# A decoder layer on one core: feed-forward blocks regrouped, four output buffers, and the second placing ahead of the third expert tile

### What does this kernel compute?

```python
x = layernorm(x + attn(x))             # one head: softmax(Q K^T / 16) V, W4
# post-LN transformer layer, 16 heads of 16, inside it:
h = ln(mha(x, ctx) @ ... + x)          # cross-attention, 375 keys
h = ln(mha(h, h) @ ... + h)            # self-attention, 112 keys
h = ln(gelu(h @ fi_w + fi_b) @ fo_w + fo_b + h)   # 256 -> 1024 -> 256
x = layernorm(x + h)
# experts:
scores = x @ centroids.T; expert = argmax(scores)
alpha  = sigmoid(sum(x * centroids[expert]))
y = x + relu(ln(x)*gamma_e + beta_e @ W1e.T + b1e) @ W2e.T + b2e   # e = expert of the token
x = layernorm(x + (alpha * y + (1 - alpha) * x))
```

### What was edited?

FEED makes block 0 a group of its own and pairs the others, so that the last group is blocks 5 and 6. ORDER is written anew for it, from the first words to the last. The normalised output rows of a tile lie in one of four buffers (SENT) and no longer in one of two. After the last stage of ORDER, VectorE does `place_rest` and `name_parts` (slots of the rows that did not fit, and the experts of their parts) ahead of the load-dependent `normalise_tile(2)`, `normalise_tile(3)` follows at once, and in the loop `finish_tile(t - 1)` comes after `add_tile(t)` and `base_tile(t + 1)`, except for the last tile. GpSimd scatters four of the seven blocks' spare rows, then does tile 0's deviation, the parameters' gather and the first part's gather, then the other three blocks and the second part.

```diff
-FEED = [(0, 1), (2, 3), (4, 5), (6,)]
+FEED = [(0,), (1, 2), (3, 4), (5, 6)]
...
+SENT = 4
...
-    "pv*2 sx f2 f1 sy zf zn rk f1 sc zx f1*2 rk sb sc zb al f2 zf rk zb al sx zn f2 zb zx al f1 sc zf f1 room rk al f2 zx zn sc zf en rk en "
-    "zb zx al ei sc zb first ei first rk first*6 zn first*2 al tot first*6 ")
...
+    "cm*2 qk ex cm*2 pv*2 sv sh sx zf sx f2 tk zx al ex f1 qk cm*2 zf f1 qk cm tk cm ex*2 sh sy zb tk ex tk ex zn ex*3 zx sb pv*2 f1 sc zb f1 "
+    "zn sy sx sb sc f2 rk sx zf f2 zx zf f1 sc rk zx al*2 zb zn*2 f1 sc f1 zb rk*2 al*2 f1 room f2 zf en f2 zb zn zx en zf ei zn sc first*2 "
+    "zx first sc first rk al ei zb first rk first*2 al first*2 tot first*7 ")
...
-        ys = at_late(2 * D, 4624).rearrange("p (r d) -> p r d", r=2)
+        ys = at_late(SENT * D, 4624).rearrange("p (r d) -> p r d", r=SENT)
...
             def finish_tile(j):
                 dve.wait_ge(t_rstd, j + 1)
-                if j >= 2:
-                    dve.wait_ge(y_sent[j % 2], 16 * (j // 2))
-                v.tensor_scalar(ys[:, j % 2], ...
+                if j >= SENT:
+                    dve.wait_ge(y_sent[j % SENT], 16 * (j // SENT))
+                v.tensor_scalar(ys[:, j % SENT], ...
...
+            place_rest()
+            name_parts()
             normalise_tile(EARLY)
-            place_rest()
             gain_tile(EARLY)
-            name_parts()
+            normalise_tile(EARLY + 1)
...
-                for j, step in ((t, rows_tile), (t + 1, gain_tile), (t + 2, normalise_tile), (t - 1, finish_tile), (t, add_tile), (t + 1, base_tile)):
+                for j, step in ((t, rows_tile), (t + 1, gain_tile), (t + 2, normalise_tile), (t - 1 if t == E else -1, finish_tile), (t, add_tile), (t + 1, base_tile),
+                                (t - 1 if t != E else -1, finish_tile)):
...
-            for t in range(E + 1):
-                if t:
-                    send(t - 1)
-                if 0 < t < E:
-                    inverse_deviation(N_NORM + t, 128, t_stats, t_rstd, t, eps=2)
-                for b in ((0, 1, 2, 3, 4, 5), (6,))[t] if t < 2 else ():
...
-                if t == 0:
-                    inverse_deviation(N_NORM + t, 128, t_stats, t_rstd, t, eps=2)
-                    pool.wait_ge(more_placed, 3)
-                if t == 1:
-                    gather_params(0)
-                    gather_part(0, 0)
-                if 1 <= t < SUBS:
+            pool.wait_ge(more_placed, 2)
+            for b in range(4):
+                scatter_more(b)
+            inverse_deviation(N_NORM, 128, t_stats, t_rstd, 0, eps=2)
+            pool.wait_ge(more_placed, 3)
+            gather_params(0)
+            gather_part(0, 0)
+            for b in range(4, BLOCKS):
+                scatter_more(b)
+            gather_part(0, 1)
+            for t in range(1, E + 1):
+                send(t - 1)
+                if t < E:
+                    inverse_deviation(N_NORM + t, 128, t_stats, t_rstd, t, eps=2)
+                if 2 <= t < SUBS:
                     gather_part(0, t)
```

More of the change, by code:

```diff
@@ L251, in decoder_layer @@
         hiddenT = take(FC * KEPT_BLOCKS * BLOCK).rearrange("p (f n) -> p f n", f=FC)
-        zero = arena[:, top[0] - 2 * XW:top[0]].rearrange("p (r w) -> p r w", r=2)
+        zero = arena[:, top[0] - SENT * XW:top[0]].rearrange("p (r w) -> p r w", r=SENT)
         pairs = hiddenT.rearrange("p f n -> p (f n)")[:, 0:8 * C * S]
         QTa, KTa = [pairs[:, t * 4 * C * S:(t + 1) * 4 * C * S].rearrange("p (r c s) -> p r c s", r=2, c=C) for t in range(2)]
-        assert 8 * C * S + 2 * XW <= FC * KEPT_BLOCKS * BLOCK
+        assert 8 * C * S + SENT * XW <= FC * KEPT_BLOCKS * BLOCK
         moved_rows = take(2 * D).rearrange("p (r d) -> p r d", r=2)
@@ L379, in decoder_layer @@
         x1_moved, rows_moved = [[sem(f"{name}_moved{u}") for u in range(B)] for name in ("x1", "rows")]
-        y_sent = (sem("y_sent0"), sem("y_sent1"))
+        y_sent = [sem(f"y_sent{i}") for i in range(SENT)]
         tile_in = [sem(f"tile_in{i}") for i in range(4)]
@@ L533, in _ @@
                     for t in range(TILES):
-                        sp.dma_start(tile_rows(t), zero[:, t % 2]).then_inc(zero_in, 16)
+                        sp.dma_start(tile_rows(t), zero[:, t % SENT]).then_inc(zero_in, 16)
                 if 3 <= u < 5:
@@ L584, in _ @@
                     load_tile(t)
-            for t in (E - 1, E):
-                sp.wait_ge(y_sent[t % 2], 16 * (t // 2 + 1))
+            for t in range(E + 1 - SENT, E + 1):
+                sp.wait_ge(y_sent[t % SENT], 16 * (t // SENT + 1))
         @block.tensor
@@ L1356, in finish_tile @@
                 dve.wait_ge(t_rstd, j + 1)
-                if j >= 2:
-                    dve.wait_ge(y_sent[j % 2], 16 * (j // 2))
-                v.tensor_scalar(ys[:, j % 2], yrow[:, j % 2], meanvar[:, (N_NORM + j) % NR, 0:1], rstd[:, (N_NORM + j) % NR], ALU.subtract, ALU.mult)\
+                if j >= SENT:
+                    dve.wait_ge(y_sent[j % SENT], 16 * (j // SENT))
+                v.tensor_scalar(ys[:, j % SENT], yrow[:, j % 2], meanvar[:, (N_NORM + j) % NR, 0:1], rstd[:, (N_NORM + j) % NR], ALU.subtract, ALU.mult)\
                     .then_inc(t_y_ready, 1)
@@ L1373, in _ @@
             for t in range(EARLY - 1, E + 2):
-                for j, step in ((t, rows_tile), (t + 1, gain_tile), (t + 2, normalise_tile), (t - 1, finish_tile), (t, add_tile), (t + 1, base_tile)):
+                for j, step in ((t, rows_tile), (t + 1, gain_tile), (t + 2, normalise_tile), (t - 1 if t == E else -1, finish_tile), (t, add_tile), (t + 1, base_tile),
+                                (t - 1 if t != E else -1, finish_tile)):
                     if t == 5 and step == add_tile:
                         used = parts_used(dve)
-                    if 0 <= j <= E and (j, step) != (EARLY, gain_tile) and not (step == rows_tile and mixed(j) is None):
+                    if 0 <= j <= E and (j, step) not in ((EARLY, gain_tile), (EARLY + 1, normalise_tile)) and not (step == rows_tile and mixed(j) is None):
                         step(j)
@@ L1542, in _ @@
             g.tensor_copy(xrows[:, :, TOKEN], token[:, :]).then_inc(setup, 1)
-            g.iota(zero[:, :, TOKEN], pattern=[[128, 2]], base=B * S, channel_multiplier=1,
+            g.iota(zero[:, :, TOKEN], pattern=[[128, SENT]], base=B * S, channel_multiplier=1,
                    allow_small_or_imprecise_dtypes=True).then_inc(setup, 1)
@@ L1625, in send @@
                 pool.wait_ge(t_y_ready, j + 1)
-                if j >= 2:
-                    pool.wait_ge(y_sent[j % 2], 16 * (j // 2))
+                if j >= SENT:
+                    pool.wait_ge(y_sent[j % SENT], 16 * (j // SENT))
                 g.indirect_dma_start(out=out, out_offset=bass.IndirectOffsetOnAxis(ap=tile_token[:, j:j + 1], axis=0),
-                                     in_=ys[:, j % 2], in_offset=None, bounds_check=B * S + 255).then_inc(y_sent[j % 2], 16)
+                                     in_=ys[:, j % SENT], in_offset=None, bounds_check=B * S + 128 * SENT - 1).then_inc(y_sent[j % SENT], 16)
             def gather_params(m):
@@ L1644, in gather_part, with scatter_more @@
                                      bounds_check=E * 128 - 1).then_inc(part_in[k], 16)
+            def scatter_more(b):
+                g.indirect_dma_start(out=x_more, out_offset=bass.IndirectOffsetOnAxis(ap=token_slot2[:, b:b + 1], axis=0),
+                                     in_=xrows[:, b], in_offset=None, bounds_check=(MIXED + B) * 128 - 1).then_inc(more_scattered, 16)
             used = None
-            for t in range(E + 1):
-                if t:
-                    send(t - 1)
-                if 0 < t < E:
-                    inverse_deviation(N_NORM + t, 128, t_stats, t_rstd, t, eps=2)
-                for b in ((0, 1, 2, 3, 4, 5), (6,))[t] if t < 2 else ():
[L1653 to L1656, removed]
-                if t == 0:
-                    inverse_deviation(N_NORM + t, 128, t_stats, t_rstd, t, eps=2)
-                    pool.wait_ge(more_placed, 3)
-                if t == 1:
-                    gather_params(0)
-                    gather_part(0, 0)
-                if 1 <= t < SUBS:
+            pool.wait_ge(more_placed, 2)
[11 more added lines that the diff above has]
+                if t < E:
+                    inverse_deviation(N_NORM + t, 128, t_stats, t_rstd, t, eps=2)
+                if 2 <= t < SUBS:
                     gather_part(0, t)
@@ L1688, in _ @@
                     send(t)
-                    further.callback(pool.wait_ge, y_sent[t % 2], 16 * (t // 2 + 1))
+                    further.callback(pool.wait_ge, y_sent[t % SENT], 16 * (t // SENT + 1))
 def kernel(**inputs):
@@ L1737 @@
     x_more = nc.dram_tensor("x_more", ((MIXED + B) * 128, XW), F32, kind="Internal").ap()
-    out = nc.dram_tensor("out", (B * S + 256, D), F32, kind="ExternalOutput").ap()
```

(1 more changed line is left out.)

### What does the profiler show before the change?

One profiled execution on the slowest core, in us unless ns is written; L12 is line 12 of the kernel. 1 busy time (PEld: TensorE's weight loads), 2 busy tenths in 40 slices (PEclk: granted clock), 3 DMA queues, 4 the chain that ended last, 5 costly groups with the idle time before them and its releaser, 6 DMA issues.

```text
span 377.9 us, 10072 instructions
## 1 busy us (share of the span) xinstructions
PE 356.2 (94%) x4096; PEld 292.7 (77%) x4096; DVE 270.4 (72%) x767; ACT 153.5 (41%) x335; POOL 118.4 (31%) x221
## 2 busy tenths in 40 slices
PE   8999989999999998999999999999998799998992
PEld 7878677778778777787877888877897799897571
DVE  6278688698897997968979667788777645533531
ACT  1421445534454354366543663655222242223130
POOL 5142205204022032050300252435346417752331
PEclk9999999999999999999999999999999699999998
DMA  7960711304012021070000000795461463599300
GB/s 233 353 199 3 224 43 22 106 3 118 9 43 83 2 74 55 2 290 6 3 26 2 4 12 3 285 421 212 177 283 44 155 221 144 156 404 424 158 16 33
DMA packets 13441, 47.72 MB, mean 126 GB/s; under 512 B 1984, under 2 KB 7840, under 8 KB 11472
## 3 DMA queue, kind: packets, MB, share of 16 engines
q1 hardware_dynamic: 11424, 34.42, 26.2%
q0 software_dynamic: 1824, 12.35, 8.3%
q10 hardware_dynamic: 144, 0.26, 0.2%
HBM read 40.29 MB, written 4.91 MB: 120 GB/s over the span
## 4 chain that ended last, share of the span: by engine, by line
PE 69%; DVE 10%; DMA 8%; POOL 5%; issue 5%; ACT 2%; SPq 1%; POOLq 0%; DVEq 0%
PE banks L630 11%; PE banks L839 7%; PE banks L849 6%; PE banks L806 6%; PE banks L826 6%; PE banks L616 6%; DMA arena<-moe,part_row 5%; DVE arena L1167 5%; PE banks L623 4%; PE banks L784 4%; PE banks L689 2%; ACT arena L1448 2%; PE banks L812 2%; PE banks L636 2%; DMA arena<-weights 2%
## 5 line engine op out<-in xcount | busy, mean ns | idle before, releaser
L1167 DVE TENSOR_REDUCE arena<-banks 112x2 f32<-112x750 f32 (+1 forms) x128 | 77.4, 658 | 14.6 <-PE banks L790 10.7
L1448 ACT ACTIVATE arena<-banks 125x896 f32<-125x896 f32 (+2 forms) x80 | 57.3, 766 | 44.2 <-PE banks L812 40.4
L630 PE MATMUL banks<-arena 128*112 128x256 f32 (+2 forms) x220 | 56.3, 386 | 1.2 <-ACT arena L1448 0.6
L1551 POOL TENSOR_TENSOR vareps<-meanvar,scal 128x1 f32<-128x1 f32 (+1 forms) x46 | 10.5, 229 | 143.9 <-DVE meanvar L1035 136.7
L630 PEld LDWEIGHTS banks<-arena 128*112 128x112 f32 (+2 forms) x220 | 37.4, 183 | 10.4 <-ACT arena L1448 1.6
L1495 ACT ACTIVATE arena<-banks,consts 128x128 f32<-128x128 f32 x64 | 18.3, 369 | 41.3 <-PE banks L644 41.3
L644 PE MATMUL banks<-arena 128*128 128x128 f32 x256 | 32.8, 288 | 2.3 <-issue 2.0
L644 PEld LDWEIGHTS banks<-arena 128*128 128x128 f32 x256 | 31.7, 202 | 3.7 <-issue 3.6
L806 PE MATMUL banks<-arena 32*125 32x112 f32 x768 | 29.2, 281 | 2.4 <-ACT arena L1448 2.0
L806 PEld LDWEIGHTS banks<-arena 32*125 32x125 f32 x768 | 24.0, 183 | 8.4 <-DVE arena L1167 2.8
L655 PE MATMUL banks<-arena 128*128 128x256 f32 x128 | 29.0, 379 | 0.0
(11 more groups left out here) (191 smaller groups left out, 599.5 us busy)
## 6 DMA issues: line engine op xcount, KB each, us to landing
arena<-moe SPq DMA_DIRECT2D x8, 2048.0 KB, 7.9
arena<-ctxT SPq DMA_DIRECT2D x8, 375.0 KB, 3.6
x_slots<-arena SPq DMA_DIRECT2D x8, 130.0 KB, 2.6
arena<-x_slots SPq DMA_DIRECT2D x8, 130.0 KB, 2.2
arena<-weights SPq DMA_DIRECT2D x2, 512.0 KB, 6.6
arena<-rows SPq DMA_DIRECT2D x1, 1024.0 KB, 11.9
arena<-weights SPq DMA_DIRECT2D x1, 1024.0 KB, 5.3
arena<-fi SPq DMA_DIRECT2D x2, 512.0 KB, 4.1
```

What stands on the lines that cost most here:

```text
L630: last = mm(dst[0:rows, 0:D], src[:, k], w[:, k], start=k == 0, stop=k == C - 1)
L1167: last = v.tensor_reduce(negmax[0:S, n // 2 % 2, kind, at:at + 2 * HD + 1:2 * HD], half_scores(visit, half)[0:S, :, read], AX.X, ALU.max, ...
L1448: a.activation(probsT[0:used, lo:hi, n % RT, 2 * half:2 * half + 2], half_scores(visit, half)[0:used, :, lo * S:hi * S].rearrange("p j (b ...
```

### What were the times without the change?

| what | value |
|---|---|
| time, median of 3 | 380.64 us (379.79 to 380.71) |
| the profiled execution | 379.76 us, span 377.9 us |
| TensorE busy | 356.2 us (94%) |
| VectorE busy | 270.4 us (72%) |
| ScalarE busy | 153.5 us (41%) |
| GpSimd busy | 118.4 us (31%) |
| DMA in the chain that ended last | 8% of the span |
| TensorE in that chain | 69% of the span |

### Faster or slower?

Change in run time: -1.2%.

| | time, us |
|---|---|
| before, median of 5 | 380.64 (379.79 to 381.12) |
| changed, median of 5 | 376.14 (375.09 to 378.60) |
| ratio | 0.9882, 95% interval 0.9851 to 0.9912 |
| profiled execution of the changed kernel | 378.60, span 376.9 |

What follows compares the result with a forecast made beforehand. The prediction took TensorE to bound the kernel, with unchanged matmuls. From 380.6 us it took 2.6 us among the tiles and 1.8 us at the join, giving 376.2 us, range 373.5 to 379.6 us.

Steps and rivals of the forecast that it cites:

- its larger term: Among the expert tiles: TensorE's waits ahead of first layers and for gathered weights go, 2.6 us gained.
- 1.8 us at the join: Between feed-forward and experts: less idle time and a higher clock, up to 4.4 us, taken as 1.8 us.
- three waits of TensorE: Among the tiles: two waits ahead of first layers, 2.0 us in all, and 0.6 us for gathered weights, all removed.
- The step that failed: Among the tiles: four buffers, finish_tile moved back and the earlier normalise_tile(3) take away VectorE's two waits, 2.0 us of TensorE's.
- a cost at the join: On VectorE at the join: placing now stands in front of block 6's chain and lessens the gain; no separate size.
- the mixed tile would find its weights: At the mixed tile: first gathers leave some 8 us earlier, so TensorE's 0.6 us wait for weights goes.
- at most 3.15 and 1.25 us: At the join: 3.15 us of TensorE idle time and 1.25 us of low clock over 32 matmuls, 4.4 us together.
- a cap of 4 us: At the join: block 6's chain lets tile 2 be normalised only at 307.14, against its transpose at 311.47.
- only the join and the tiles could change: On TensorE: same matmuls, so only idle time and clock change, at the join and among the tiles; no separate size.
- The feared rival: At the join: blocks 5 and 6 bunch, block 6's scatter lands 4 to 5 us later; about 382 us, slower side 0.09.

Runs made afterwards that it cites:

- second profile of the whole change: The changed kernel, unaltered, profiled again beside the experiments, against the kernel before (379.76 us in its profile): 375.19 us, span 373.5.

### Why the sum was right and the reason for its larger term was not

The change took 4.5 us off 380.64 us (ratio 0.9882, 95% interval 0.9851 to 0.9912), and 376.2 us had been forecast as 2.6 us of waits among the expert tiles plus 1.8 us at the join between feed-forward and experts, the stretch from the last second layer to tile 2. In the traces of before and changed kernel they are 3.1 and 1.4 us: the errors of 0.5 and 0.4 us cancel, and that the sum came within 0.1 us of the measured time is in part luck.

**The main cause is the place of the placing on VectorE.** The placing works out the slots of the rows that did not fit into their expert's tile, and the experts of their parts. Before, VectorE idled 5.6 us for the load of tile 2 and then did the placing, some 6 us of small operations on which nothing of tile 2 depends. Everything that GpSimd does for the tiles hangs behind it: the scatters of the spare rows, the deviations, the gathers of the mixed tile's weights. GpSimd's first scatter of spare rows (start and duration in us, operation, wait before it) in the kernel before, in the changed kernel, and in the kernel before with the placing alone moved:

```profile
312.31 0.98 POOL L1655 DMA_INDIRECT x_more<-xrows,token_slot  x1 [8.89 <-DVE token_slot L1265]
...
308.39 0.97 POOL L1651 DMA_INDIRECT x_more<-xrows,token_slot  x1 [3.02 <-DVE token_slot L1266]
...
311.85 0.97 POOL L1655 DMA_INDIRECT x_more<-xrows,token_slot  x1 [6.24 <-DVE token_slot L1265]
```

It began 2.8 us ahead of tile 2's first layer before (315.14 us), 5.4 us ahead of it in the changed kernel (313.76) and 5.1 us ahead with the placing alone moved (316.99). With that, three waits of TensorE went at once: 0.8 us behind tile 0's deviation, 1.2 us behind an output buffer and 0.6 us for the gathered weights. Moving the placing alone on the kernel before gave 2.3 us (interval 1.3 to 3.3) and a tiles' stretch of 52.63 us against 55.41 before and 52.31 with everything. Putting it back alone in the changed kernel left 0.8 of 4.8 us and a stretch of 55.49 us; GpSimd's first scatter and tile 2's first layer then began together (314.31 and 314.28 us).

**The step that failed.** The prediction credited the tiles' gain to the four output buffers, to finish_tile (the normalising of a tile's output rows) being moved back and to an early normalise_tile(3), and booked the placing as a cost at the join. Four buffers alone changed nothing (ratio 1.0003): TensorE came sooner to the mixed tile, and waited there 1.8 us for the gathered weights in place of 0.6. GpSimd's new order alone (four scatters, then the first gather) changed nothing (1.0013). With finish_tile put back the changed kernel was as fast (0.9875 against 0.9874), and with two buffers its tiles took 0.38 us longer. The normalise_tile(3) was not tried by itself. The three waits were added up as if each could be removed by itself; they were serial guards of one late chain, and their sum came out near the truth because the change removed the head of that chain.

**The tiles, 2.6 us forecast, 3.1 measured.** TensorE is busy 52.21 of 52.31 us there now. Its idle time fell from 2.65 to 0.10 us, which is the 2.6 us of the forecast; the other 0.55 us is the same 405 matmuls busy for less time (52.76 before). The forecast that the mixed tile would find its weights was right: their first gather left 12.0 us after the start of tile 2's first layer before and 2.2 us after it in the changed kernel, some 10 us earlier where 8 had been forecast.

**The join, net 1.8 us forecast, 1.4 measured, of two terms that were both mis-sized.** From the last second layer of the feed-forward to tile 2 the kernel went from 24.05 to 19.32 us. Of these 4.73 us, 1.91 are idle time (3.15 to 1.24) and 2.82 are the same 125 matmuls done in 18.08 us in place of 20.90, since the granted clock of the stretch rose from 0.86 to 1.00. The forecast had at most 3.15 and 1.25 us for these two: the idle time was overrated and the clock, read from 32 matmuls alone, underrated. It also set a cap of 4 us by block 6's chain of norms, scatter and load, which has to end before tile 2 can be normalised. The cap was passed, as that chain itself became 1.2 us shorter (16.05 to 14.9 us from the last second layer to tile 2's normalising). From that cap it went down to 1.8 us because the placing stands in front and the first layers of two blocks wait for the last self-attention output; neither was given a size, so that 1.4 us came out near it is luck. What ate most of the gain was another thing: the last second layer ends 3.35 us later, while the forecast held that only the join and the tiles could change, and there only idle time and clock. Of it 1.6 us are more idle time (8.53 to 10.09), with new waits for the maxima on VectorE and the exponentials on ScalarE; the other 1.8 us are busy time of the same 3570 matmuls. Five of the six profiles with the new lists show 3.0 to 3.5 us, once a varying wait for the first load is taken off (the sixth lost more, to a lower clock at its start), so it belongs to the new order; why the matmuls are busy longer stays open (by shape and line no group of them differs by more than 0.8 us).

**The two halves need each other.** The new groups and the new order of the stages (FEED and ORDER) alone gave nothing (1.0016): the net gain up to tile 2 was there, but tile 2's load and the placing behind it now came later against TensorE, which waited 2.95 us ahead of tile 3; the tiles took 58.17 us. With the placing in front and the rest of the tiles' part they take 52.3 us in either order (52.63 us with the placing alone). The feared rival, that the last pair's norms and ranks would bunch and block 6's scatter come too late, is half of this: it happened to the kernel with the new lists alone, through the placing, and not to the whole change.

### What carries over to other kernels?

When an engine waits for a load, look for work in its stream that does not need the load and that other engines hang on; moving it ahead pays by what hangs on it. Here some 6 us of such work, moved ahead, gave 2.3 us by itself, and 4.0 us were lost when it was put back in the changed kernel. Waits that show one after another on the bounding engine are not to be added up as separate gains: remove one alone, and the next may grow by as much (1.2 us gone at one tile, 1.2 us more at the next). Price a stretch with idle time and a low clock by its busy time against the same matmuls at full clock, not by one group of them.

### What did the hardware show that was not expected?

**The same join ran with the clock up and with it down.** In the profiled execution of the changed kernel with finish_tile put back, TensorE's instructions up to tile 2 are those of the whole change, its waits in the join are the same within 0.02 us, and yet (300 to 308 us, columns as in the stretches above):

```profile
298.00:300.00 2.00, 2.00 (x11) 2.00 (x10) 1.69 (x11) 0.54 (x2) 1.55 (x6) 0.50 0.16 66
300.00:308.00 8.00, 8.00 (x39) 8.00 (x39) 3.83 (x25) 3.11 (x12) 2.40 (x3) 0.50 0.10 35
```

against, in the second profile of the whole change:

```profile
298.00:300.00 2.00, 1.97 (x18) 1.78 (x17) 1.75 (x12) 0.59 (x2) 1.55 (x6) 1.00 0.17 70
300.00:308.00 8.00, 8.00 (x65) 7.64 (x65) 6.73 (x42) 5.44 (x20) 2.37 (x3) 1.00 0.10 36
```

At 0.50, the level of 1.2 GHz, 39 matmuls ran in the 8 us in which 65 run at 1.00 (2.4 GHz), and the join took 23.52 in place of 19.32 us: 4.2 us of one execution. Before the fall TensorE had two short waits, 0.54 and 0.64 us. Among the six profiles with the new lists this was the only fall in the join; all five with the old lists have one, after waits of up to 1.6 us:

```profile
292.00:294.00 2.00, 0.47 (x5) 0.38 (x4) 1.75 (x9) 0.00 (x0) 1.36 (x4) 1.00 0.21 64
...
298.00:300.00 2.00, 2.00 (x12) 2.00 (x10) 0.83 (x5) 0.90 (x3) 1.80 (x4) 0.50 0.19 66
```

That is the kernel before: busy for 0.47 of 2 us, and at 0.50 some microseconds later, when it has no gap any more. The Trainium skill, "TensorE: Matmul & The Clock Gate", section "What's actually happening", says that a monitor sets the gate by how busy the engine has been recently, and that it looks in windows that run freely and do not start with the kernel. Two executions of one instruction pattern with different clocks are in keeping with that; no run here shows the windows themselves.

**An output's rows land late while weights are gathered.** The scatter of one tile's output took 2.5 us at the least and 15.6 us at the most from issue to landing in the kernel before, the long ones among the gathers (the median of the four issued between 320 and 350 us is 11.7 us); in the changed kernel's second profile the most was 11.6 us. It was this that a buffer had to cover, and tiles follow one another every 7.25 us. GpSimd is held some 1.0 us by each of these indirect transfers, and where they follow one another it starts one every 1.3 us. The Trainium skill, "DMA: Bandwidth & Descriptors", section "Latency and other measured facts", gives about 1 us for the first byte of a transfer issued from GpSimd, and puts it down to GpSimd's work of writing the descriptors; the rows here, mostly 0.97 to 1.1 us of GpSimd's time each, agree with the second half, and show nothing of the first byte.
